# Latent attention with a gated linear branch: attention and combination in one block, the weight product in the last unit, one tile projected ahead

**Profiler page.** The page is one execution under the profiler, slowest core; times in us unless marked ns, Lnnn a source line. Parts: engine busy times, 40 slices in busy tenths (PEclk is TensorE's granted clock), DMA queues, the critical chain, the costliest instruction groups (busy, mean ns, idle before and its releaser), DMA issues. The chain is left out here.

```text
span 1458.8 us, 27828 instructions
## 1 busy us (share of the span) xinstructions
PE 1383.0 (95%) x9808; PEld 1120.5 (77%) x9808; DVE 1155.1 (79%) x1336; ACT 769.5 (53%) x840; POOL 111.4 (8%) x150
## 2 busy tenths in 40 slices
PE   4999689999999999999999999999999899599998
PEld 4888567777778888887878888887888788278887
DVE  4666388898898898989888898899788699476664
ACT  3322356656665656565666656656656566332221
POOL 0000111101001000000010000000100000112121
PEclk9999899999999999999999999999999999899999
DMA  6423565545425424333142421421422511345652
GB/s 253 144 73 101 161 201 160 164 136 145 126 84 153 116 93 99 109 101 108 54 147 62 126 83 54 126 83 54 131 58 61 217 57 58 117 125 158 183 171 87
DMA packets 111949, 172.77 MB, mean 118 GB/s; under 512 B 9224, under 2 KB 68904, under 8 KB 109096
## 3 DMA queue, kind: packets, MB, share of 16 engines
q1 hardware_dynamic: 97528, 111.10, 24.7%
q0 software_dynamic: 13552, 59.60, 14.0%
q10 hardware_dynamic: 832, 1.57, 0.5%
HBM read 123.75 MB, written 48.50 MB: 118 GB/s over the span
## 5 line engine op out<-in xcount | busy, mean ns | idle before, releaser
L1093 ACT CAST prob_h<-prob 128x1024 fp32r<-128x1024 f32 (+1 forms) x288 | 289.8, 1006 | 245.8 <-DVE prob L1174 195.7
L1087 ACT ACTIVATE prob<-score_ps 128x1024 f32<-128x1024 f32 (+1 forms) x288 | 281.9, 979 | 170.5 <-PE score_ps L946 117.2
L1192 DVE TENSOR_TENSOR prob_l<-prob,prob_h 128x1024 fp32r<-128x1024 f32 (+1 forms) x288 | 336.0, 1167 | 39.7 <-ACT prob_h L1093 38.3
L946 PE MATMUL score_ps<-q_h,key_slot 64*128 64x512 f32 x1792 | 357.8, 393 | 7.9 <-DMA key_slot<-keys 7.8
L968 PE MATMUL out_ps<-prob_h,value_slot 64*128 64x512 f32 (+1 forms) x1792 | 340.4, 377 | 5.5 <-DVE prob_l L1192 5.0
L1187 DVE TENSOR_TENSOR total<-total,prob 128x1024 f32<-128x1024 f32 (+1 forms) x256 | 294.9, 1152 | 0.0
L1174 DVE TENSOR_SCALAR prob<-prob 128x1024 f32<-128x1024 f32 x224 | 155.1, 692 | 80.3 <-ACT prob L1087 80.1
L946 PEld LDWEIGHTS score_ps<-q_h,key_slot 64*128 64x128 f32 x1792 | 170.9, 185 | 48.2 <-DMA key_slot<-keys 7.3
L968 PEld LDWEIGHTS out_ps<-prob_h,value_slot 64*128 64x128 f32 x1792 | 170.7, 185 | 48.1 <-DVE prob_l L1192 12.2
L946 PE MATMUL score_ps<-q_l,key_slot 64*128 64x512 f32 x896 | 177.7, 391 | 0.0
L946 PE MATMUL score_ps<-rot_hh,key_slot 64*128 64x512 f32 x896 | 177.5, 390 | 0.0
(11 more groups left out here) (192 smaller groups left out, 1975.5 us busy)
## 6 DMA issues: line engine op xcount, KB each, us to landing
key_slot<-keys SPq DMA_DIRECT2D x144, 256.0 KB, 2.7
value_slot<-values SPq DMA_DIRECT2D x144, 128.0 KB, 2.0
rows<-heads_rows SPq DMA_DIRECT2D x32, 512.0 KB, 5.7
rot_hh<-turned POOLq DMA_DIRECT2D x30, 512.0 KB, 6.2
heads_rows<-head_rows POOLq DMA_DIRECT2D x15, 1024.0 KB, 9.5
turned<-rot_hl POOLq DMA_DIRECT2D x14, 1024.0 KB, 5.1
rot_l<-turned POOLq DMA_DIRECT2D x30, 256.0 KB, 7.6
wo<-in_w_o POOLq DMA_DIRECT2D x1, 4096.0 KB, 13.3
```

The costliest lines, as they stand in the source:

```text
L946: mm = pe.matmul(score_ps[:, half, c * 512:(c + 1) * 512], keys_of[ROWS[r], :], moving[par][ROWS[r], half * HW + c * 512:half * HW + (c + ...
L1087: nc.scalar.activation(prob[half][:, 0:width], score_ps[:, half, 0:width], ACT.Exp, scale=QK_SCALE).then_inc(exp_done, 1)
L1093: nc.scalar.copy(prob_h[half][:, 0:width], prob[half][:, 0:width]).then_inc(high_done, 1)
L1192: nc.vector.tensor_tensor(p_l, p, p_h, ALU.subtract).then_inc(split, 1)
```

**Starting point.**

- median of three runs: 1460.11 us (1458.19 to 1461.9)
- the profiled execution, its time: 1460.29 us
- the profiled execution, its span: 1458.8 us
- TensorE matmul busy: 1383.0 us (95%)
- VectorE busy: 1155.1 us (79%)
- ScalarE busy: 769.5 us (53%)
- GpSimd busy: 111.4 us (8%)
- mean granted TensorE clock: 0.988

**Task.**

```python
xn = layernorm(x)
c_Q, c_KV = xn @ W_DQ.T, xn @ W_DKV.T                       # 128 wide
q = concat(c_Q @ W_UQ.T, rope(c_Q @ W_QR.T))                # 16 heads, 128 + 64
k = concat(c_KV @ W_UK.T, rope(xn @ W_KR.T))
v = c_KV @ W_UV.T                                           # 16 heads, 128
scores = where(causal, clip(q @ k.T, -80, 80), -inf)
attn = softmax(scores / sqrt(192)) @ v
s = attn @ W_O.T                                            # 2048 x 512
g = silu(xn @ weight.T + top-2-of-8 LoRA experts(xn))       # 2048 x 512
return x + s * g
```

**Patch.** The combination becomes part of the attention block, so that no block boundary lies between them. Its buffers take over the places of attention buffers that are no longer used by then (not shown). The weights W_O and W_UV are loaded in five pieces during unit 13. Their product is made in the corner pair of unit 15, in the banks of PSUM that hold scores. During unit 15 SyncE loads the rows and scales of tiles 0 and 1, GpSimd scales and splits tile 0, and TensorE projects tile 0 between the last pair's scores and the weighing of its values. The cores of the diff, by engine; lines that only change a name are left out.

```diff
 # SyncE, pair(t, unit, k, slot, kind, prev), behind the loads of keys and values
+                if not unit.has_next and kind == FULL and isinstance(k, int) and k == 1:
+                    sp.wait_ge(merge_split, HEADS)
+                    sp.wait_ge(summed_up, UNITS - 1)
+                    sp.wait_ge(heads_stored, 16 * (UNITS - 2))
+                    sp.wait_ge(inverses_out, 16)
+                    for par in range(2):
+                        load_rows(par, par)
+                        load_scale(par, par)
+                    load_rest(0, 0)
...
             sweep(sp, pair)
+            load_rows(2, 0)
+            load_scale(2, 0)
+            sp.wait_ge(scored, 2 * PAIRS)
+            load_rest(1, 1)
+            load_rows(3, 1)
+            load_scale(3, 1)
+            sp.wait_ge(out_read, 2 * UNITS)
+            sp.dma_start(one_of(heads_out, UNITS - 1), head_rows[:, :]).then_inc(last_stored, 16)
...
 # GpSimd
+            pool.wait_ge(passed, 16 * (UNITS - 2))
+            weights = [(wo_parts[0][:, h:h + 4, :], w_o[:, h:h + 4, :]) for h in (0, 4)]
+            weights.append((wo_parts[0][:, 8:WO_FIRST, :], w_o[:, 8:WO_FIRST, :]))
+            weights.append((wo_parts[1], w_o[:, WO_FIRST:HEADS, :]))
+            weights.append((uv, w_uv.rearrange("p (h l) -> p h l", h=HEADS)))
+            for n, (home, source) in enumerate(weights):
+                pool.wait_ge(scored, 2 * (PAIRS - 4 * COUPLES - 2 * (COUPLES - 1) + 4 + n))
+                pool.dma_start(home, source).then_inc(weights_in, 16)
             during(UNITS - 2, 0, has_second=False)
...
-            pool.wait_ge(scored, 2 * (PAIRS - 2 * COUPLES) + 1)
-            pool.dma_start(top.wo[:, :, :], w_o).then_inc(weights_in, 16)
             during(UNITS - 1, 1, has_next=False, has_second=False)
-            pool.wait_ge(summed_up, UNITS - 1)
-            pool.dma_start(top.uv[:, :, :], w_uv.rearrange("p (h l) -> p h l", h=HEADS)).then_inc(weights_in, 16)
...
+            pool.wait_ge(scale_in[0], 16)
+            spread(0)
+            pool.wait_ge(rows_in[0], 32)
+            pool.wait_ge(scale_spread[0], 1)
+            for half in range(2):
+                heads = slice(half * UHEADS, (half + 1) * UHEADS)
+                nc.gpsimd.tensor_tensor(rows[0][:, heads, :], rows[0][:, heads, :], scale[0][:, heads, :],
+                                        ALU.mult).then_inc(scaled, 1)
+            pool.wait_ge(scale_in[1], 16)
+            spread(1)
+            for half in range(2):
+                heads = slice(half * UHEADS, (half + 1) * UHEADS)
+                pool.wait_ge(rows_high, half + 1)
+                nc.gpsimd.tensor_tensor(rows_l[0][:, heads, :], rows[0][:, heads, :], rows_h[0][:, heads, :],
+                                        ALU.subtract).then_inc(rows_split, 1)
...
 # TensorE, pair: the late pair of the last unit, ahead of its two halves of scores
+                if kind == LATE and not unit.has_next:
+                    pe.wait_ge(merge_split, HEADS - 2)
...
+                if kind == LATE and not unit.has_next:
+                    pe.wait_ge(merge_split, HEADS)
 # TensorE, pair: the corner pair
                     if unit.has_next:
                         for half in range(2):
                             pe.wait_ge(exp_done, 2 * t + 1 + half)
                             latent(unit.next_couple, 1 - par, half)
+                    else:
+                        pe.wait_ge(weights_in, 80)
+                        for h in range(HEADS):
+                            if h % 2 == 0 and h < 4:
+                                pe.wait_ge(exp_done, 2 * t + 1 + h // 2)
+                            since(pe, merge_split, h - 3)
+                            pe.matmul(merge_ps[h % 4], uv[:, h, :], wo[h], start=True, stop=True).then_inc(merged, 1)
 # TensorE, the end
             sweep(pe, pair)
+            pe.wait_ge(exp_done, 2 * PAIRS - 1)
+            project(0, 0)
             pe.wait_ge(values_in, 16 * PAIRS)
             for half in range(2):
                 weigh(PAIRS - 1, half, 1, FULL, True)
+            pe.wait_ge(summed, 2 * (PAIRS - UNITS))
+            sum_up(1, score_ps[:, 0, DIM:2 * DIM])
             pe.wait_ge(exp_done, 2 * PAIRS)
+            project(1, 1)
+            with pe.Fori(1, COUPLES) as n:
+                for par in range(2):
+                    pe.wait_ge(times[par], n)
+                    project(2 * n + par, par)
 # ScalarE, pair: behind exponential and high part of a half, in the last pair but one of the last unit
+                        if closes(unit, kind, k, 2):
+                            high_half(0, 0, half)
 # ScalarE, the corner pair of the last unit
+                else:
+                    for h in range(HEADS):
+                        act.wait_ge(merged, h + 1)
+                        nc.scalar.copy(merged_h[:, h, :], merge_ps[h % 4]).then_inc(merge_high, 1)
                 begin(1)
 # VectorE, the corner pair of the last unit
+                    else:
+                        dve.wait_ge(early_in, 16)
+                        nc.vector.reciprocal(early_sums[:, :], early_sums[:, :]).then_inc(inverted, 1)
+                        for h in range(HEADS):
+                            dve.wait_ge(merge_high, h + 1)
+                            nc.vector.tensor_tensor(merged_l[:, h, :], merge_ps[h % 4], merged_h[:, h, :],
+                                                    ALU.subtract).then_inc(merge_split, 1)
 # VectorE, the end
+            dve.wait_ge(rows_split, 2)
+            scale_rows(1, 1, 0)
+            scale_rows(2, 0, 1)
             gates(0, 0)
+            gates(1, 1)
+            finish(0, 0, 0)
+            gates(2, 0)
+            finish(1, 1, 0)
+            dve.wait_ge(late_in, 16)
+            nc.vector.reciprocal(late_sums, late_sums).then_inc(inverted, 1)
```

More of the change, by code:

```diff
@@ L73, in raw, with homes @@
     return ap.bitcast(F32)
+WO_FIRST = 13
+def homes(nc, ctx, side, words, sets):
+    made = []
+    for tensors in sets:
+        with ExitStack() as lent:
+            made.append([lent.enter_context(nc.sbuf_tensor(name, [P, width], dt, side=side)) for name, width, dt in tensors])
+    ctx.enter_context(nc.sbuf_tensor("home_of_" + sets[0][0][0], [P, words], F32, side=side))
+    return made
 class Persistent:
@@ L102, in __init__ @@
         self.sums = ctx.enter_context(nc.sbuf_tensor("sums", [P, 512], F32, side="right"))
[L103 to L109, removed]
+        (self.q_h, self.q_l, self.rot_hh, self.rot_l0), (self.merged_l,) = homes(nc, ctx, "right", 4 * HQ, (
+            (("q_h0", HQ, F32R), ("q_l0", HQ, F32R), ("rot_hh0", HQ, F32R), ("rot_l00", HQ, F32R)),
+            (("merged_l", HEADS * DIM, F32R),)))
+        (self.total,), (self.rows,) = homes(nc, ctx, "right", HQ, ((("total0", HQ, F32),), (("rows0", HQ, F32),)))
 def prepare(nc, keep, x, w_all, w_uq, w_uk, w_qr, lora_b, cos, sin, keys, values, linear, turned_out):
@@ L695, in units @@
                 prev = FULL
+                closing = isinstance(m, int) and m == COUPLES - 1
                 if not (isinstance(m, int) and m == 1):
-                    with eng.Fori(1, m) as n:
+                    with eng.Fori(1, m - 1 if closing else m) as n:
                         two(t + 2 + 2 * n, unit, 2 * n, FULL)
+                if closing:
+                    two(t + 2 * m, unit, 2 * m - 2, FULL)
     units(0, 0, 0, None)
@@ L715, with attend_and_combine @@
 SPREADS = 4
-def attend(nc, keep, top, keys, values, turned, w_uv, w_o, heads_out, sums_out, inverses):
+def attend_and_combine(nc, keep, top, keys, values, turned, w_uv, w_o, heads_out, sums_out, inverses, x, linear, out):
     ctx = ExitStack()
@@ L740, in attend @@
         head_rows, sums = top.head_rows, top.sums
-        prod = [sb(f"prod{n}", [P, 512]) for n in range(4)]
-        rot_f = sb("rot_f", [P, 2, 512])
-        rot_hl = sb("rot_hl", [P, 2, 2, 512], F32R)
+        (*prod, rot_f, rot_hl), (wo_rest, uv_flat), (rows1, scale1, lin_in0, gate0) = homes(nc, ctx, "left", 10 * 512, (
+            (*((f"prod{n}", 512, F32) for n in range(4)), ("rot_f", 2 * 512, F32), ("rot_hl", 4 * 512, F32R)),
+            (("wo_rest", (HEADS - WO_FIRST) * DIM, F32), ("uv", HEADS * LAT, F32)),
+            (("rows1", HQ, F32), ("scale1", HQ, F32), ("lin_in0", DIM, F32), ("gate0", DIM, F32))))
+        rot_f = rot_f[:, :].rearrange("p (e n) -> p e n", e=2)
+        rot_hl = rot_hl[:, :].rearrange("p (w e n) -> p w e n", w=2, e=2)
         early_sums = sb("early_sums", [EARLY * UHEADS, CT])
@@ L747, in attend, with by_heads @@
         out_ps = ctx.enter_context(nc.psum_tensor("out_ps", [P, 4, 512], F32))
+        def by_heads(ap, width):
+            return ap.rearrange("p (h n) -> p h n", n=width)
+        wo_parts = [by_heads(keep.wo_first[:, :], DIM), by_heads(wo_rest[:, :], DIM)]
+        wo = [wo_parts[h // WO_FIRST][:, h % WO_FIRST, :] for h in range(HEADS)]
+        uv = by_heads(uv_flat[:, :], LAT)
```

(142 more changed lines are left out.)

220 lines of the change are left out of this document (30 added, 190 removed).

**Effect.** The edit hardly moved the run time (-0.35%).

| | before | after |
|---|---|---|
| median, 8 runs each | 1459.4 us | 1454.24 us (1453.24 to 1455.65) |
| ratio of after to before | | 0.9965, 95% interval 0.9956 to 0.9974 |
| span of the profiled execution | 1458.8 us | 1452.2 us |

The change makes the kernel 5.2 us faster, 0.35%. The prediction was 1446 us, a gain of 14. The direction was right; nearly two thirds of the expected gain are missing.

A forecast was written before the change was run, and what follows sets the result against it. TensorE was taken to set the time in full pairs and the last 16 tiles, with a seam between. Gain 32 - 6 - 7 - 4 - 1 = 14 us, so 1446 us, range 1437 to 1455.

The forecast's parts named there:

- The seam shrinks by about 32 us: Between the last full pairs and first projection, 36.4 us: the product and waits go, tile 0 fills the wait; 32 us gained.
- The product in the corner pair costs 6 us net: First pair of the last unit: VectorE's splits take 10.5 us for 16, against idle 1.63 and 4.25; net about 6 us.
- One stall for keys behind the rows of tiles 0 and 1: Last unit: SyncE's row and scale issues delay a key load; stall of 5 to 7 us, lower clock, 7 us in all.
- GpSimd's work for tile 0 beside VectorE: GpSimd multiplies and splits tile 0 while VectorE is nearly full, slowing VectorE; 4 us lost.
- W_O now comes earlier and in pieces: Last unit's first pair: the 4.25 us wait for keys behind the 4 MB load of W_O counted as a gain.
- 1 us for the smaller changes at the end: Smaller changes at the kernel's end, not named one by one, cost 1 us.
- The slower case: GpSimd's work blocks VectorE much longer, 20 us, and the key stall doubles, 14 us: about 1467 us; chance of slower 0.06.

**Why the prediction was right in direction and too large.**

The main cause of the measured 5.2 us: the change takes 32.3 us out of the seam between attention and projection, and 27 us come back in stretches of the kernel that had run nearly full before. TensorE bounds those stretches, so whatever was moved there and isn't free shows in full. 9.0 us came back in the corner pair of the last unit, 9.9 in its full pairs, 4.9 in units 13 and 14, 3.3 in the projections. The forecast had put 18 us on such costs. The largest miss is the load of the weights in unit 13, which it put at nothing; then come the product in the corner pair, 3 us too small, and the projections, 2.3 us too small. The measured 1454 us still lies within the stated 1437 to 1455, but at its slow end: the width of the range, and not the sum, took it in.

- *The seam shrinks by about 32 us, since only the last values and the sums must stay.* Right: 32.3 us. In the kernel before, the product's matmuls took 15.9 us of the seam's 36.4 (7.10 and 8.82) and the standing still between their two parts 13.85. With tile 0 put behind the last values again, the kernel took 1457.91 us against 1454.24, and the stretch from the last unit's corner on 3.5 us more, so the tile ahead is worth about 3.5 us of it.
- *The product in the corner pair costs 6 us net, paced by VectorE's splits at 0.63 us.* This step failed: the pace was that of TensorE, and the term was mis-sized: it cost 9.0. The 0.63 us came from a row of three splits at 1277.95 that VectorE reached late, behind a split of rows of 1.22 us, and then caught up on. A float32 matmul of 512 columns takes two records of 0.43 us on TensorE, 0.86 us a head, and 16 of them 13.8 us, against 10.1 for the splits (16 at 0.63; the forecast wrote 10.5). The trace of the kernel before had this pace already: 32 matmul records for 16 heads, and in the first part of the product splits 0.86 us apart. The forecast's own terms, 10.5 less the 1.63 and 4.25 us of waits that go, give 4.6 and not 6, and no reason is given for the rest. With half of the columns left out, the stretch lost 2.6 us and the splits ran without gaps. The Trainium skill, "FP8 and Floating Point Precision", section TensorE Precision Notes, says that true float32 takes four passes through the array. By that, and taking one column a cycle at 2.4 GHz, 512 columns would be an estimated 0.85 us; the trace agrees with 0.86, though it shows two records and not four passes.
- *One stall for keys behind the rows of tiles 0 and 1, with the lower clock behind it, 7 us; GpSimd's work for tile 0 beside VectorE, 4 us.* Right in kind and, together, in size: 11 us forecast, 9.9 measured over the last unit's full pairs. The stall was 5.76 us and the matmuls behind it began 0.43 us apart instead of 0.23 for 3.5 us; the waits for VectorE beside GpSimd's work were 2.08, 1.11 and 0.80 us. (These come to more than 9.9, as the kernel before began its first matmuls in these pairs 0.43 us apart too, behind its own 4.25 us wait.) With the rows issued in two pairs the wait for keys fell to 2.12 us and the kernel took 1451.58 us; with GpSimd's multiply and split replaced by fills as well, 1445.56. In the traces the first step brings 3.9 us of these stretches, as the second stall then grows to 2.85 us with a lower clock behind it, and the second step brings 4.4 more. While GpSimd multiplied, VectorE's sum took 3.42 us instead of 1.22. The Trainium skill, "SBUF — State Buffer", section Who interferes with whom, says that a VectorE instruction with two inputs in SBUF contends with a GpSimd instruction that reads SBUF; the rows of the sum agree with that. VectorE's clip, which has one input, was slowed too (2.29 us instead of 0.69 with the rows in two pairs), and the run with fills can't tell reading from their shorter time and earlier place.
- *W_O now comes earlier and in pieces* was counted as gain only, and this is the step that failed outright: the cost of loading the weights elsewhere was put at nothing. The load did end the 4.25 us wait in the last unit. But the pieces, gated to go out a pair apart, left together behind another wait, 3.3 MB within 3 us; the keys of a pair came 2.33 us late and the clock fell to 0.66 over 5 us. Unit 13 took 104.7 us instead of 100.5. With the pieces two pairs apart it took 100.5 again and the kernel 1451.04 us. So this load cost 4.2 us; the other 0.7 of the 4.9, in unit 14, did not go with the pieces apart (114.74 us there), and is within the spread of the traces (113.8 to 114.9).
- *1 us for the smaller changes at the end.* Too small: two tiles of projection take 22.20 us instead of 21.76, with TensorE all but never idle and at full granted clock, 3.3 us in all. Reading the high part in place of the low part gave 22.04, so the low part's new place explains about a third; the rest is open.
- *The slower case, about 1467 us.* With 20 and 14 us in place of 4 and 7 the forecast's own sum gives a loss of 9, some 1469 us. Nothing of that kind came: neither stall was longer than forecast.

By these sizes the sum would have been 32.3 - 9.0 - 9.9 - 4.9 - 3.3 = 5.2 us. That it meets the 5.2 us of the medians to the tenth is in part chance: the two traces differ by 6.6 us, of which 1.4 lie ahead of anything that was changed.

**What to carry to other kernels.**

When work is moved out of a gap into a stretch that is full, price each engine that the work passes through there, and take the slowest: a pace read where an engine catches up shows how fast that engine can go (0.63 us a split here), not what will set the pace (0.86 us a head). A load that is "earlier and in pieces" is free only if the pieces really leave apart; look at what else its issuing queue waits for, since a gate that has long been passed spaces nothing. Stalls that follow one another are tied: here the shorter first one made the second longer, so undoing one of them gained less than expected (3.9 us of the 5 to 7), and undoing both 8.3.

**What the runs showed of the hardware that was not expected.**

TensorE ran at slightly different paces that the granted clock does not show. At a granted clock of 1.00 and without idle time a full pair of attention takes 6.97 us in the even units from unit 8 on and 6.80 us in the odd ones, in the kernel before and in all seven kernels after it; the two kinds of unit run the same matmuls on other buffers. The projection shows the like: 10.88 us a tile before, 11.10 after. It repeats in every trace, so it belongs to the program and not to the execution; reading one operand from another place moved the projection by 0.08 us a tile. What sets it was not found.

GpSimd stood for 7.67 us between its broadcast for tile 0, which ended at 1174.52 us, and its multiply at 1182.19, though the rows had landed at 1171.90 and the trace names no wait; 6.17 us passed again before the next broadcast. With the rows in two pairs these gaps were 7.45 and 6.00 us. With fills in place of the multiply they were 0.13 us and none. The cause was not tried; but without the first gap the multiply would have begun while TensorE still stood for keys.
